# A twelve-layer decoder kernel on Trainium2: one attention layer rewritten as a flow over eight batches, and the order of projections and scores moved in seven others

## The chip, the cores and the metric

The kernel runs on one NeuronCore of a Trainium2 chip. The metric is the device time of one execution in microseconds. The engines are TensorE (PE; its weight loads are listed as PEld), VectorE (DVE), ScalarE (ACT), GpSimd (POOL) and SyncE (SP), which here only starts DMAs. Each runs its own list of instructions in order and waits for others by semaphores.

## The reference

The input is x, 8 batches of 256 tokens of width 256, and a context of 192 wide tokens. Four decoder layers follow, each of three parts (self-attention, cross-attention, feed-forward), so twelve stages, numbered 0 to 11. Every stage is `x = x + part(layernorm(x))`. Stage 3 is the one that is rewritten:

```python
def _L1_attn_ref(x, ln_w, ln_b, qkv_w, qkv_b, out_w, out_b):       # x is already layernorm(x)
    var = jnp.mean(jnp.square(x - mu), axis=-1, keepdims=True)
    h = (x - mu) / jnp.sqrt(var + EPS_LN) * ln_w + ln_b            # a second, inner layernorm
    qkv = (h @ qkv_w.T + qkv_b).reshape(B, N, 3, 16, 16)
    q, k, v = (jnp.transpose(qkv[:, :, i], (0, 2, 1, 3)) for i in range(3))
    q = q / jnp.maximum(jnp.linalg.norm(q, axis=-1, keepdims=True), 1e-12)
    k = k / jnp.maximum(jnp.linalg.norm(k, axis=-1, keepdims=True), 1e-12)
    attn = jax.nn.softmax(jnp.einsum('bhqd,bhkd->bhqk', q, k) * 4.0, axis=-1)
    out = jnp.einsum('bhqk,bhkd->bhqd', attn, v)                   # 16 heads of width 16
    return x + out.reshape(B, N, D) @ out_w.T + out_b
```

The other attention stages are plain softmax attention: 0 (16 heads of 16, causal with a window of 128), 1 (8 heads of 32 over the context), 4 and 7 (16 heads of 64 over the context), 5 (on selected tokens), 6 (16 heads of 16), 9 (16 heads of 64, causal) and 10 (8 heads of 64 over the context). Stage 2 is a mixer, 8 and 11 are mixtures of experts.

## The kernel before, in words

x stays on the chip in `k.X`. The stages follow each other with a barrier between them. All matrices are f32, and the trace shows each f32 matmul as two instructions, so x8 in a row of the trace is four matmuls; a transpose is one instruction. Three schemes matter here.

**`attention` (stage 3, and 5).** A loop over four pairs of batches. In each pass the whole pair is projected first: `L856` gives q and k (512 wide), `L860` gives v, DVE adds the bias (`L1032`), ACT squares (`L751`), DVE sums the squares per head (`L1039`), takes the inverse root in eleven small steps (`inverse_root`) and multiplies (`L1054`), and PE transposes the result (`L842`). Then come 16 steps of two heads (`direct_tensor`, `direct_scalar`, `direct_vector`): scores (`L523`), Exp without a maximum, since the normalised products are bounded (`L573`), and values (`L559`), whose block of weights carries ones beside v, so that the sums of the softmax come out with the values. `L533` moves those sums to the right rows, and DVE divides. Nothing of the next pair's projection is done during the steps. The inner layernorm is computed from `k.h` anew (`inner_norm`).

**`fours` (stages 0, 1 and 6).** One flow over eight batches; a step g is four heads, `NSU` steps make a batch (4 in stages 0 and 6, 2 in stage 1). PE in step g: four heads of scores (`L1808`, after the mask `L1802` in stage 0), transposes of the probabilities of heads 2 and 3 of step g-1 (`L1786`), items of the first half slot, values of step g-1 (`L1833`), transposes of heads 0 and 1 of step g, items of the second half slot. An item is one projection of another batch: hT (transposed input, `L1606`), k, q (`L1616`), v (`L1621`), o (output, `L1627`). All items after the first batch go through PSUM bank 7, so each waits until the one before it has been copied out, by ACT (hT, k, q) or DVE (v, o). DVE takes the maxima (`L1865`), ACT the Exps (`L1766`), and both copy the transposed probabilities to `PT` (`L1887`, `L1892`; `L1752`, `L1770`). The class `Fours` lists the half slots.

**`flow` (stages 4, 7, 9 and 10).** The same with two heads a step: scores (`L1397`), transposes of step g-1 (`L1410`), first-half items, values of step g-1 (`L1425`), second-half items; here items rotate through three banks. Items are `L1247`, `L1253`, `L1260`, `L1265` and `L1270` for hT, q, k, v and o. The class `Flow` spreads them over the half slots of a batch, 16 of them (8 in stage 10).

## Time and profile before

| | |
|---|---|
| runs shown | 3577.2, 3572.19 and 3577.57 us, median 3577.2 us |
| profiled execution, its own time | 3577.09 us |
| its span, first to last instruction | 3575.3 us |
| busy: PE, DVE, ACT, POOL | 85%, 51%, 40%, 6% of the span |
| mean granted TensorE clock | 0.906 of full speed |

The span is the time between the first and the last instruction in the profiled execution; 1.8 us of its time lie outside. Busy shares are means over stages that differ widely, so what a change in one stage is worth has to be read from that stage. A granted clock of 1.00 is 2.4 GHz, 0.50 is 1.2 GHz; a stretch with a value between them has parts at both.

### The profile page before, as it was taken

What the parts mean: (1) busy time and instruction counts of PE and PEld (TensorE: products, weight loads), DVE (VectorE), ACT (ScalarE), POOL (GpSimd) and SP (SyncE); (2) the same over time, 40 slices, a digit from 0 to 9 for tenths busy, and PEclk for the clock granted to TensorE, in tenths of its full rate; (3) what the DMA queues carried; (4) which work ended last, traced back from release to release, by engine and by line L of the source; (5) the groups of instructions that cost most, each with busy time, mean ns of one, the idle gap of its engine ahead of it and who ended that gap; (6) DMA issues with size and microseconds to landing.
All of it is one profiled execution on the core that took longest, in us unless ns stands there. A gap on an engine that the chain in (4) does not pass through costs nothing. (4 is left out here: it accounts for less than half of the span.)

```text
span 3575.3 us, 48738 instructions
## 1 busy us (share of the span) xinstructions
PE 3034.0 (85%) x17468; PEld 2037.6 (57%) x17468; DVE 1821.4 (51%) x4633; ACT 1443.5 (40%) x4832; POOL 216.9 (6%) x286
## 2 busy tenths in 40 slices
PE   7878757788999978788889999898999999953993
PEld 5655534445666654456666666754666666642662
DVE  5655675543555644446645566255555646650002
ACT  5756523323544533248844455100444535510110
POOL 1000000100000000000000000000000000013003
PEclk9999978868999995569999999998999999966997
DMA  1000010000000000010000000500000000041112
GB/s 51 2 17 10 21 49 0 0 0 20 3 6 5 1 15 0 0 49 1 2 31 5 5 3 1 212 0 25 1 1 1 1 9 8 5 188 49 59 59 82
DMA packets 23560, 89.20 MB, mean 25 GB/s; under 512 B 2542, under 2 KB 17101, under 8 KB 19904
## 3 DMA queue, kind: packets, MB, share of 16 engines
q1 hardware_dynamic: 20288, 79.04, 5.8%
q0 software_dynamic: 3072, 7.50, 0.7%
q8 instruction: 125, 2.05, 0.2%
q14 instruction: 75, 0.61, 0.1%
HBM read 72.74 MB, written 14.68 MB: 24 GB/s over the span
## 5 line engine op out<-in xcount | busy, mean ns | idle before, releaser
L1365 ACT ACTIVATE Pb<-ps,nm 128x256 f32<-128x256 f32 (+1 forms) x896 | 397.9, 463 | 5.9 <-DVE nm L1451 4.7
L1357 ACT ACTIVATE PT<-ps 128x512 f32<-128x512 f32 (+1 forms) x224 | 127.1, 567 | 443.7 <-PE ps L1410 443.7
L1766 ACT ACTIVATE Pb<-ps,nm 128x256 f32<-128x256 f32 (+1 forms) x640 | 280.9, 469 | 15.7 <-DVE nm L1865 11.3
L1451 DVE TENSOR_REDUCE nm<-ps 128x2 f32<-128x512 f32 x320 | 205.8, 685 | 115.9 <-PE ps L1397 115.9
L1425 PE MATMUL ps<-PT,work 128*64 128x256 f32 (+1 forms) x1792 | 229.2, 376 | 37.1 <-DVE PT L1457 33.0
L1397 PE MATMUL ps<-work 64*128 64x256 f32 (+1 forms) x1792 | 240.6, 387 | 3.5 <-ACT Pb L1365 3.5
L1410 PE MATMUL ps<-ident,Pb 128*128 128x128 f32 x1664 | 230.7, 280 | 10.6 <-DVE Pb L1473 9.7
L1253 PE MATMUL ps<-hT,arena 128*128 128x256 f32 x896 | 221.9, 394 | 0.2 <-ACT hT L1295 0.2
L1410 PEld LDWEIGHTS ps<-ident,Pb 128*128 128x128 f32 x1664 | 178.0, 141 | 73.8 <-issue 33.5
L1397 PEld LDWEIGHTS ps<-work 64*128 64x128 f32 x1792 | 154.5, 186 | 106.6 <-issue 86.4
L1270 PE MATMUL ps<-arena,work 128*128 128x256 f32 x896 | 203.5, 380 | 2.3 <-ACT work L1373 2.3
L1473 DVE TENSOR_TENSOR Pb<-Pb,rs 128x1024 f32<-128x1024 f32 x160 | 196.0, 1225 | 5.5
L1425 PEld LDWEIGHTS ps<-PT,work 128*64 128x64 f32 x1792 | 112.2, 136 | 149.6 <-issue 119.6
L1365 ACT ACTIVATION_READ_ACCUMULATOR Pb<-ps,nm 128x1 f32 x896 | 190.0, 212 | 0.0
L1253 PEld LDWEIGHTS ps<-hT,arena 128*128 128x128 f32 x896 | 167.5, 196 | 36.0 <-issue 14.2
L1270 PEld LDWEIGHTS ps<-arena,work 128*128 128x128 f32 x896 | 166.9, 190 | 27.2 <-issue 6.0
L1786 PE MATMUL ps<-ident,Pb 128*128 128x128 f32 x1152 | 161.8, 282 | 8.7 <-ACT Pb L1766 8.7
L1265 PE MATMUL ps<-arena,cT 96*128 96x512 f32 x320 | 154.0, 607 | 0.0
L1865 DVE TENSOR_REDUCE nm<-ps 128x2 f32<-128x512 f32 x192 | 124.0, 675 | 57.2 <-PE ps L1808 57.2
L1260 PE MATMUL ps<-cT,arena 96*128 96x256 f32 x640 | 152.5, 383 | 0.0
L1786 PEld LDWEIGHTS ps<-ident,Pb 128*128 128x128 f32 x1152 | 128.0, 143 | 39.9 <-issue 28.2
L1295 ACT ACTIVATE work<-ps 128x512 f32<-128x512 f32 x154 | 93.3, 606 | 139.7 <-PE ps L1265 85.0
(322 smaller groups left out, 5118.3 us busy)
## 6 DMA issues: line engine op xcount, KB each, us to landing
work<-moe SPq DMA_DIRECT2D x10, 2048.0 KB, 27.4
arena<-moe SPq DMA_DIRECT2D x6, 2048.0 KB, 13.4
arena<-w SPq DMA_DIRECT2D x2, 4224.0 KB, 13.6
cT<-ctxT SPq DMA_DIRECT2D x32, 192.0 KB, 2.9
arena<-w SPq DMA_DIRECT2D x1, 4096.0 KB, 12.7
xb<-work SPq DMA_DIRECT2D x2, 2048.0 KB, 9.1
Pb<-xb SPq DMA_DIRECT2D x8, 512.0 KB, 4.8
arena<-w SPq DMA_DIRECT2D x2, 1282.0 KB, 5.3
```

The costliest lines, as they stand in the source:

```text
L1253: i = nc.tensor.matmul(out[:, x * S:(x + 1) * S], wq[:, m, (c + x) * P:(c + x + 1) * P], k.hT[:, m, a * S:(a + 1) * S], start=m == 0, stop ...
L1260: i = nc.tensor.matmul(out[:, x * S:(x + 1) * S], wk[:, m, (c + x) * P:(c + x + 1) * P], kv_in[0:kr, m, a * S:(a + 1) * S], start=m == 0, ...
L1265: i = nc.tensor.matmul(out, kv_in[0:kr, m, a * S + t * P:a * S + (t + 1) * P], wv[:, m, c0:c0 + BANK], start=m == 0, stop=m == KD - 1)
L1270: i = nc.tensor.matmul(out[:, 0:D], OT[u % 4][:, m, c * P:(c + 1) * P], wo[:, m, :], start=m == 0, stop=m == L.NC - 1)
L1365: nc.scalar.activation(probs(g, j, qt), k.ps[:, j, lo:hi], ACT.Exp, bias=k.nm[:, g % 16, m:m + 1], accum_out=k.sums[:, g % 16, m:m + 1]).t ...
L1397: m = nc.tensor.matmul(k.ps[:, j, lo:hi], QT[a][rows, i, qt * P:(qt + 1) * P], KT[a][rows, i, 0:hi - lo], start=not masked, stop=True, ski ...
L1410: m = nc.tensor.transpose(k.ps[:, 4 + j, n * P:(n + 1) * P], probs(s, j, qt)[:, kt * P:(kt + 1) * P], k.ident[:])
L1425: m = nc.tensor.matmul(k.ps[j * L.dh:(j + 1) * L.dh, 6, q0:S], V[u % 2][:, kt, (2 * i + j) * L.dh:(2 * i + j + 1) * L.dh], k.PT[:, s % 2, ...
L1451: m = nc.vector.tensor_reduce(k.nm[:, g % 16, 2 * j:2 * j + 2], src.rearrange("p (q n) -> p q n", q=2), AX.X, ALU.max, negate=True)
L1473: m = nc.vector.tensor_tensor(x, x, r.unsqueeze(2).to_broadcast([P, 4, S]), ALU.mult)
L1766: nc.scalar.activation(Pb[:, r, lo:hi], k.ps[:, r, lo:hi], ACT.Exp, bias=nm[:, g % 8, m:m + 1], accum_out=sums[:, g % 8, m:m + 1]).then_in ...
L1786: m = nc.tensor.transpose(k.ps[:, 4 + r % 2, n * P:(n + 1) * P], Pb[:, r, lo + kt * P:lo + (kt + 1) * P], k.ident[:])
```

## The change

Stage 3 leaves `attention` for a new function `direct`, a flow over eight batches with four heads a step, so 32 steps. In `direct` the inner layernorm is only a scale: the variance of a normalised row follows from the outer inverse deviation (`inner_root`, `inner_apply`), and no sums over the rows are taken again. Scores of four heads go to four banks, ACT takes two Exps of 1024 columns a step, values of four heads go to one bank. The finished chunk of heads is copied (`leaving`), transposed (`turning`), divided by its sums on DVE, transposed back (`returning`) and copied. Items are placed by the class `Direct`: in batch u the transposes qT and kT of batch u+1, its v, then hT and the two qk halves of batch u+2, and o of batch u-1.

In `Fours` hT moves to an earlier half slot and o to a first half. In stages 0 and 6 the scores of heads 0 and 1 of a step are issued at the end of the step before (`ahead`); in stage 1 they stay together. ACT copies first-half items before the fourth head's Exps instead of after them, and DVE copies `PT` 0 at the end of its step instead of before the items. In `Flow` the items of a batch are dealt evenly over its steps, the first of each step to the first half.

```diff
 class Flow:
-            slots = 2 * self.NSU
-            placed = [(x * slots // len(prep), 0, n, it) for n, (x, it) in enumerate(zip(range(len(prep)), prep))]
...
+            queue, plain = prep, len(prep)
+            for x, it in enumerate(late):
+                queue.insert(plain * (x + 2) // (len(late) + 2) + x, it)
+            for i in range(self.NSU):
+                share = queue[i * len(queue) // self.NSU:(i + 1) * len(queue) // self.NSU] if u >= 0 else ()
+                for x, it in enumerate(share):
+                    self.place(2 * (u * self.NSU + i) + (x > 0), it)
 class Fours:
+        self.ahead = () if self.NSU == 2 else (0, 1)
+        self.behind = range(len(self.ahead), 4)
...
-                for kind, v, slot in (("k", u + 1, 0), ("q", u + 1, 1 if self.NSU == 2 else 2),
-                                      ("v", u + 1, 2 if self.NSU == 2 else 4), ("o", u - 1, 2 * self.NSU - 1),
-                                      ("hT", u + 2, 2 * self.NSU - 1)):
+                where = (0, 1, 2, 3, 3) if self.NSU == 2 else (0, 2, 4, 3, 6)
+                for (kind, v), slot in zip((("k", u + 1), ("q", u + 1), ("v", u + 1), ("hT", u + 2), ("o", u - 1)), where):
 def fours, scalar
-                        if r == 3 and ended:
-                            values(act, ended)
+                        if r == 3:
+                            if ended:
+                                values(act, ended)
+                            for n in F_.slot(g, 0):
+                                scalar_item(act, n)
 def fours, tensor
+            def scores(g, heads):
...
+                if g:
+                    pe.wait_ge(k.probs_ready, 8 * (g - 1) + 2 * (heads[-1] + 1))
...
             for g in range(GT + 1):
+                scores(g, F_.behind)
...
                     for r in (0, 1):
                         transpose_probs(g, r)
+                    if F_.ahead:
+                        scores(g + 1, F_.ahead)
 def fours, vector
-                    dve.wait_ge(k.pT_ready, 4 * g + 1)
-                    nc.vector.tensor_copy(PT[:, 0, 0:used], k.ps[:, 4, 0:used]).then_inc(k.pT_copied_v, 1)
...
                 for n in F_.slot(g, 1):
                     vector_item(dve, n)
+                if g < GT:
+                    dve.wait_ge(k.pT_ready, 4 * g + 1)
+                    nc.vector.tensor_copy(PT[:, 0, 0:used], k.ps[:, 4, 0:used]).then_inc(k.pT_copied_v, 1)
+class Direct:
...
+                plan = [(2 * u * self.NSU + n, x) for n, x in enumerate((
+                    ("qT", u + 1, 0), ("kT", u + 1, 0), ("v", u + 1, 0), ("hT", u + 2, 0), ("qk", u + 2, 0),
+                    ("qk", u + 2, 1), ("o", u - 1, 0))) if 0 <= x[1] < B]
...
+def direct(k, layer):
...
+    def inner_root(dve, done):
...
+        nc.vector.tensor_tensor(tmp2, k.rstd[:], k.rstd[:], ALU.mult).then_inc(k.root_step, 1)
...
+        nc.vector.tensor_scalar(var2, tmp2, -EPS, 1.0 + EPS, ALU.mult, ALU.add).then_inc(k.root_step, 1)
...
+        inverse_root(k, dve, var2, rstd2, tmp2, done + 2)
...
+    def normalise(dve, u):
...
+        for t in range(2):
+            dve.wait_ge(k.squared, 2 * u + t + 1)
+            nc.vector.tensor_reduce(ss[:, 32 * t:32 * (t + 1)], sq[:, t, :].rearrange("p (j d) -> p j d", d=L.dh), AX.X,
+                                    ALU.add).then_inc(k.qk_step, 1)
...
+        inverse_root(k, dve, ss, inv, k.rt[:], base + 3, k.qk_step)
...
+            nc.vector.tensor_tensor(qkn[:, t, :].rearrange("p (j d) -> p j d", d=L.dh),
+                                    raw[:, t, :].rearrange("p (j d) -> p j d", d=L.dh), by,
+                                    ALU.mult).then_inc(k.qk_normed, 1)
...
+        elif kind in ("qT", "kT"):
+            pe.wait_ge(k.qk_normed, 2 * (u + 1))
...
+        @block.scalar
...
+            for g in range(GT + 1):
...
+                    for b in range(2):
+                        act.wait_ge(k.scores_ready, 4 * g + 2 * b + 2)
+                        nc.scalar.activation(E[g % 2][:, 2 * b:2 * b + 2, :], k.ps[:, 2 * b:2 * b + 2, :],
+                                             ACT.Exp).then_inc(k.probs_ready, 1)
...
+                if i == 3 and u + 2 < B:
+                    for t in range(2):
+                        square(act, u + 2, t)
...
+        @block.vector
...
+            for g in range(GT + 3):
+                u, i = divmod(g, NSU)
+                n = turning(g)
+                if n is not None:
...
+                    dve.wait_ge(k.r_ready, n + 1)
...
+                    if u % 2 and i == 3 and p < NPAIR:
+                        inner_root(dve, INNER + (ROOT + INNER) * (p - 1) + ROOT)
...
+                    if i == 3 and u + 2 < B:
+                        normalise(dve, u + 2)
```

**Stage 3 on PE.** Before, in the middle of a pass: steps of two heads, scores (`L523`) and values (`L559`) of two heads in turn, and nothing else between them.

```order
L842 MATMUL ps<-ident,work 128x128 x16
L523 MATMUL ps<-work 128x256 x8
L559 MATMUL ps<-PT,work 32x256 x4
L523 MATMUL ps<-work 128x256 x4
L559 MATMUL ps<-PT,work 32x256 x4
```

Now, from the last step of batch 1 to the second step of batch 2 (`L2266` scores of four heads, `L2108` o, `L2283` values, `L2293` turning, `L2102` qT and kT, `L2299` returning, `L2095` v):

```order
L2266 MATMUL ps<-work 128x256 x8
L2108 MATMUL ps<-arena,work 128x256 x4
L2283 MATMUL ps<-PT,work 32x256 x8
L2293 MATMUL ps<-ident,work 128x128 x4
L2266 MATMUL ps<-work 128x256 x8
L2102 MATMUL ps<-ident,work 128x128 x4
L2283 MATMUL ps<-Pb,work 32x256 x8
L2299 MATMUL ps<-ident,work 128x128 x2
L2102 MATMUL ps<-ident,work 128x128 x4
L2266 MATMUL ps<-work 128x256 x8
L2095 MATMUL ps<-arena,hT 128x256 x4
```

The transposes of q and k (the first `L2102`) stand right behind the first scores of a batch, and everything after them on PE stands behind their wait.

On DVE the same place, the last step of batch 1 (`L2322` and `L2326` divide the chunk that PE has turned, `L2150` adds o to x, `L2021` to `L323` are `inner_root`, whose repeats are left out, `L2051` begins `normalise` of batch 3, `L2061` ends it):

```order
L2322 RECIPROCAL sums<-ps 128x8 x2
L2326 TENSOR_TENSOR work<-ps,sums 128x4x16 x4
L2150 TENSOR_TENSOR X<-ps,X 128x512
L2021 TENSOR_TENSOR small<-rstd 128x4
L2023 TENSOR_SCALAR small<-small 128x4
...
L2051 TENSOR_REDUCE nm<-work 128x32 x2
L2054 TENSOR_SCALAR nm<-nm 128x64
...
L2061 TENSOR_TENSOR work<-work,rs 128x512 x2
```

`normalise` of a batch stands behind the division of a chunk that PE turns at the end of that step, and `qT` of the same batch is PE's second item of the next step.

**Stage 4 on PE, the last two steps of batch 1.** Before (`L1265` v, `L1247` hT, `L1253` q of the next batch):

```order
L1397 MATMUL ps<-work 128x256 x4
L1410 MATMUL ps<-ident,Pb 128x128 x8
L1265 MATMUL ps<-arena,cT 128x512 x2
L1425 MATMUL ps<-PT,work 64x256 x4
L1265 MATMUL ps<-arena,cT 128x512 x2
L1397 MATMUL ps<-work 128x256 x4
L1410 MATMUL ps<-ident,Pb 128x128 x8
L1425 MATMUL ps<-PT,work 64x256 x4
L1247 MATMUL ps<-ident,h 128x128 x4
```

Now (each line number is 9 higher):

```order
L1406 MATMUL ps<-work 128x256 x4
L1419 MATMUL ps<-ident,Pb 128x128 x8
L1274 MATMUL ps<-arena,cT 128x512 x2
L1434 MATMUL ps<-PT,work 64x256 x4
L1274 MATMUL ps<-arena,cT 128x512 x2
L1406 MATMUL ps<-work 128x256 x4
L1419 MATMUL ps<-ident,Pb 128x128 x8
L1274 MATMUL ps<-arena,cT 128x512 x2
L1434 MATMUL ps<-PT,work 64x256 x4
L1256 MATMUL ps<-ident,h 128x128 x4
```

The last step of the batch now has a projection between the transposes and the values.

**Stage 6 on PE, one step of a batch and the start of the next.** Before (`L1808` scores of four heads, `L1786` transposes, `L1616` q, `L1833` values):

```order
L1808 MATMUL ps<-work 128x256 x8
L1786 MATMUL ps<-ident,Pb 128x128 x8
L1616 MATMUL ps<-hT,arena 128x256 x4
L1833 MATMUL ps<-PT,work 32x256 x8
L1786 MATMUL ps<-ident,Pb 128x128 x8
```

Now (`L1820`, `L1798`, `L1626`, `L1852` are the same, `L1616` is hT):

```order
L1798 MATMUL ps<-ident,Pb 128x128 x8
L1626 MATMUL ps<-hT,arena 128x256 x4
L1852 MATMUL ps<-PT,work 32x256 x8
L1798 MATMUL ps<-ident,Pb 128x128 x8
L1820 MATMUL ps<-work 128x256 x4
L1616 MATMUL ps<-ident,h 128x128 x4
L1820 MATMUL ps<-work 128x256 x4
```

The scores of four heads are two groups of two heads, and hT stands between them in this step.

## Rows read from the trace of the kernel before

**Rows 1.** Windows, stages 3 and 4: length, busy of each engine (instructions), clock.

```profile
521.00:862.00 341.00, 267.50 (x1384) 152.65 (x1384) 165.53 (x452) 104.20 (x209) 34.71 (x44) 0.79 0.03 13
862.00:1316.00 454.00, 436.50 (x2464) 296.99 (x2464) 256.69 (x467) 216.30 (x710) 9.41 (x4) 0.99 0.02 7
```

**Rows 2.** Timeline of PE, stage 3: start, us, line, tiles, xcount, idle before.

```profile
553.78 3.57 PE L842 MATMUL ps<-ident,work 128*128 128x128 f32 x16 [9.18 <-DVE work L1054]
...
561.42 1.13 PE L523 MATMUL ps<-work 32*128 32x256 f32 x8
562.49 1.06 PE L559 MATMUL ps<-PT,work 128*32 128x256 f32 x8
```

**Rows 3.** Timeline of PE, stage 6: one item, then parts of one step.

```profile
1642.96 1.89 PE L1616 MATMUL ps<-hT,arena 128*128 128x256 f32 x8
...
1647.61 1.15 PE L1808 MATMUL ps<-work 32*128 32x256 f32 x16 [0.51 <-ACT Pb L1766]
1648.68 1.09 PE L1786 MATMUL ps<-ident,Pb 128*128 128x128 f32 x8
...
1651.44 1.07 PE L1833 MATMUL ps<-PT,work 128*32 128x256 f32 x16
```

**Rows 4.** Timeline of PE, stage 4.

```profile
1041.17 1.13 PE L1397 MATMUL ps<-work 64*128 64x256 f32 x8
...
1044.32 1.08 PE L1425 MATMUL ps<-PT,work 128*64 128x256 f32 x8 [0.99 <-DVE PT L1457]
...
1079.63 1.98 PE L1265 MATMUL ps<-arena,cT 96*128 96x512 f32 x4
```

**Rows 5.** Timeline of ACT, stage 3: two Exps of 512 columns.

```profile
562.65 1.09 ACT L573 ACTIVATE PT<-ps 128x512 f32<-128x512 f32 x2 [1.28 <-PE ps L523]
```

**Rows 6.** Timeline of DVE: normalising in stage 3, a small reciprocal in stage 1.

```profile
539.14 0.69 DVE L1039 TENSOR_REDUCE nm<-Pb 128x32 f32<-128x512 f32 x1 [0.69 <-ACT Pb L751]
539.87 0.20 DVE L1046 TENSOR_SCALAR nm<-nm 128x64 f32<-128x64 f32 x1
...
542.89 1.29 DVE L1054 TENSOR_TENSOR work<-PT,rs 128x512 f32<-128x512 f32 x2
...
286.60 0.19 DVE L1881 RECIPROCAL rs<-sums 128x8 f32<-128x8 f32 x1
```

**Rows 7.** Windows, stage 3: idle and busy PE with its clock.

```profile
547.00:553.80 6.80, 0.02 (x1) 0.05 (x1) 5.73 (x15) 1.77 (x9) 3.35 (x8) 0.50 0.00 0
553.80:557.00 3.20, 3.20 (x15) 3.20 (x16) 1.24 (x2) 1.65 (x3) 0.00 (x0) 0.50 0.00 0
557.00:597.00 40.00, 38.89 (x279) 21.36 (x277) 17.04 (x50) 19.23 (x37) 0.00 (x0) 1.00 0.00 1
...
720.00:754.00 34.00, 34.00 (x137) 15.65 (x136) 4.51 (x9) 9.85 (x19) 0.00 (x0) 0.50 0.00 0
```

**Rows 8.** Waits of PE in stage 4, steady part: total us, times, longest.

```profile
PE ps L1425 <- DVE PT L1457: 9.6, 10, 1.0
```

**Rows 9.** Waits of PE in stage 10, steady part.

```profile
PE ps L1425 <- DVE PT L1457: 4.2, 5, 1.0
```

**Rows 10.** Waits of PE in stage 1, six batches (288 to 412 us).

```profile
PE ps L1616 <- ACT work L1642: 10.4, 6, 1.7
PE ps L1627 <- DVE work L1667: 7.7, 6, 1.3
PE ps L1606 <- DVE X L1662: 4.3, 5, 0.9
```

**Rows 11.** Windows, steady parts of stages 0 and 6.

```profile
32.00:230.00 198.00, 169.45 (x1683) 122.47 (x1683) 126.35 (x435) 147.48 (x597) 14.97 (x33) 0.98 0.01 2
1590.00:1800.00 210.00, 181.96 (x1704) 130.21 (x1703) 144.12 (x321) 169.57 (x608) 14.96 (x33) 0.99 0.01 1
```

**Rows 12.** Timeline of PE: masked scores, four heads in stage 0, two in stage 9.

```profile
94.05 0.94 PE L1808 MATMUL ps<-work 32*128 32x256 f32 x16
...
2602.69 0.92 PE L1397 MATMUL ps<-work 64*128 64x256 f32 x8
```

More of the change, by code:

```diff
@@ L49, in __init__ @@
         self.parts = 2 if dh == 16 else 1
-        fours = dh == 16 and not normed and not selected
-        self.order = [2 * g + j for j in range(2) for g in range(4)] if dh == 16 and not fours else list(range(self.per))
+        self.order = [2 * g + j for j in range(2) for g in range(4)] if selected else list(range(self.per))
         self.rows = max(dh, 32)
@@ L1121, in __init__ @@
         self.at = {}
[L1122 to L1123 removed]
+        self.turn = 0
         for u in range(-1, B):
@@ L1159, in __init__, with place @@
             self.items.append(("o", B - 1, q, "v"))
+    def place(self, slot, item):
+        kind, u, c = item
+        engine = "v"
+        if kind != "o":
+            engine = "aav"[self.turn % 3]
+            self.turn += 1
+        self.at.setdefault(slot, []).append(len(self.items))
+        self.items.append((kind, u, c, engine))
     def slot(self, g, half):
@@ L1788, in transpose_probs @@
                 m.then_inc(k.pT_ready, 1)
+            def scores(g, heads):
+                if g == GT:
+                    return
+                u, i = divmod(g, NSU)
+                a = u % 2
+                if i == 0 and heads[0] == 0:
+                    copies(pe, F_.ends("qk", u))
+                if g:
+                    pe.wait_ge(k.probs_ready, 8 * (g - 1) + 2 * (heads[-1] + 1))
+                if masked:
+                    for r in heads:
+                        nc.tensor.matmul(k.ps[:, r, 0:used], k.identb[:], k.triangle[L.mask][:],
+                                         start=True, stop=False, skip_group_check=True)
+                for qt in (1, 0):
+                    lo, hi = columns(qt)
+                    for r in heads:
+                        rows = slice(32 * r, 32 * (r + 1))
+                        m = nc.tensor.matmul(k.ps[:, r, lo:hi], QT[a][rows, i, qt * P:(qt + 1) * P],
+                                             KT[a][rows, i // parts, 0:hi - lo], start=not masked, stop=True,
+                                             skip_group_check=masked)
+                        if qt == 0:
+                            m.then_inc(k.scores_ready, 1)
```

419 lines of the change are left out of this document (361 added, 58 removed).

## The prediction

> **What bounds the kernel now.** I read the windows by stage first, then PE's waits within each stage that the change touches, then the timelines. PE is the busiest engine in nearly all of them, but the stages differ. Stage 3 takes 341 us with PE busy 267.5 us at a clock of 0.79, stage 4 takes 454 us with PE busy 436.5 us at 0.99 [rows 1]. So stage 3 has 73 us of idle PE and much of its work at half clock, and stage 4 (like 7 and 9, its kind) has next to nothing to give. In stage 3 the reader should see two things. In each pass PE stands still while DVE normalises q and k: 9.18 us before the transposes `L842` [rows 2]. And a step of two heads costs 1.13 us for scores and 1.06 for values [rows 2], while in stage 6 four heads cost 1.15 and 1.07 [rows 3]: heads in four row or column groups of the array run side by side, and stage 3 uses two groups at a time. The steady parts of stages 0 and 6 leave PE idle for 28.6 and 28.0 us [rows 11].
>
> **Stage 3, the new sum.** The trace has no `direct`, but every operation has a near relative. At full clock, from starts in a row: scores of four heads 1.07, values 1.05, a projection of four matmuls of 256 columns 1.85 [rows 3]; a qk half, two matmuls of 512 columns, 1.9 [rows 4]; eight transposes 1.0, so four 0.5 and two 0.27 [rows 3]. Two Exps of 1024 columns are four of 512, 2.2 us a step [rows 5].
>
> PE's list for one batch, from the qT transposes on (moment Q): qT 0.5, values 1.05, returning 0.27, kT 0.5, together 2.3; step 1: scores 1.07, v 1.85, values 1.05, turning 0.5, hT 0.5, together 5.0; step 2: scores, qk, values, returning, qk, 6.2; step 3: scores, o, values, turning, 4.5. That is 18.0 us from Q to the end of turning in step 3 (moment T). ACT's Exps fit under it.
>
> At T the path leaves PE. DVE's division in step 3 waits for PE's turning, and `normalise` of the batch that comes two later stands behind it, while PE's qT of that same batch is the second thing in the next step. DVE from T to Q: two reciprocals and four small multiplications at about 0.19, 1.15; adding o, half of 1.29, 0.65; two sums of squares 1.3; the maximum and eleven root steps 3.0 (539.87 to 542.89); two multiplications 1.3 [rows 6]. Together 7.4 us, of which PE covers 1.07 with the next scores; the rest is a stall. The squares on ACT end about at T, under the division. Where batch u is odd and not the last such (1 and 3), `inner_root` stands in front too: thirteen small steps at 0.2, so 10.0. Queued behind PE's wait are the values, the transposes and the next scores, so everything waits.
>
> So four batches of 25.4 and two of 28.0 us, 157.6. Ahead of the first Q: `inner_root` 2.9, scaling h 1.6, eight transposes at half clock 2, a block boundary 1, then DVE's outer statistics and second root 6.8, q and k bias 1.3, `normalise` of batch 0 5.6, transposes, two qk halves and bias 6.5, `normalise` of batch 1 5.9: 33.6 us in all. After the last Q: batch 6 without projections of its own 14.3, batch 7 and the chain of copy, turn, divide, return, o 21.3, the boundary 2.0: 37.6. `inner_apply` on ACT stands before an Exp in batches 0, 2 and 4, 0.8 each. Sum 231 us at full clock.
>
> **The clock.** Each stall is long enough to lower it: in 547.0 to 553.8, with PE idle, it was 0.50, stayed 0.50 for 3.2 us of busy PE, and was 1.00 from 557 on [rows 7]. That costs 1.6 us of work after a stall. But in the third pass PE worked without a gap from 720 to 754 at 0.50 [rows 7], which cost 17 us. Three passes of four were like the first. I take 2.5 us for each of seven stalls, between 1.6 and 17, near the common case: 17.5 us. Stage 3: 249, against 341: **minus 92**.
>
> The Trainium skill (TensorE: Matmul & The Clock Gate, Part 1 on the clock gate) says the throttled state is the default and that activity releases it. By that the common case would hold at every stall and the time come out some 6 us lower; the window 720 to 754, busy throughout at 0.50, does not agree.
>
> **Stages 4, 7, 9, 10.** A step with no item between transposes and values waits 0.99 us for `PT` [rows 4]; ten such waits, 9.6 us, in stage 4 [rows 8]. Eight of them go, since every step but two of the last batch now has a first-half item of 1.85 us to cover the copy: 7.7 us, three times, and 5 in stage 10 (4.2 and some neighbours) [rows 9]. PE's work is the same. Bounds 0 and -33; I take **minus 28**, near the whole, since the cover is twice the wait.
>
> **Stage 1.** q waited 1.7 us for bank 7 because ACT copied k after the fourth head's Exps and the `PT` copy (about 1.4 us); now it copies before them. o and hT waited 1.3 and 0.9 [rows 10]; with hT first, ACT's copy takes the place of DVE's addition. On the other side DVE's `PT` 0 copy now stands behind the o item, and the next transposes wait some 0.35 us for it. Net 2.3 us a batch, seven and a half batches: **minus 17**. Bounds: -28 (all these waits) and 0.
>
> **Stages 0 and 6.** Scores issued two heads early hide the wait for Exps, but two heads cost PE as much as four: 1.13 us for two [rows 2, 4], 1.15 for four [rows 3]; masked, 0.92 for two and 0.94 for four [rows 12]. So each step gains a group: 32 times 1.07, 34 us, in stage 6, and 32 times 0.86, 27.5, in stage 0. Against it stands all the idle time, 28.6 of 198 and 28.0 of 210 us, scaled to the eight batches 31 and 30 [rows 11]. New waits remain: heads 2 and 3 of the next step wait for the fourth head's Exps, which now stand behind ACT's copy of k or q; I put 0.35 us twice a batch, 5 in all. Sum 61.5 + 5 - 61, **plus 5**. Bounds: +61 if the old waits stay, -30 if heads 2 and 3 overlap heads 0 and 1 across the step boundary, where nothing stands between; neither end has a row, and the middle is where PE is simply full.
>
> **Sum.** -92 -28 -17 +5 is -132. The profiled execution took 3577.1 us (span 3575.3), the median of the runs is 3577.2, so no correction: **3445 us**.
>
> **Rivals.**
>
> *The stall is hidden.* If DVE finished `normalise` before PE's qT, stage 3 would be bound by PE: six stalls of 6.3 and two `inner_root` less, 43 us, and most of the clock term with it: about 190, and 3386 us. For it: DVE idles some 3 us before T. Against: the order on DVE puts the division first. 0.10.
>
> *The half clock holds.* As in 720 to 754 [rows 7], through all of stage 3: PE's 18 us double in six batches, with ends and start 140 us more, stage 3 at 371 and the time 3567; in a batch or two, 3465 to 3500. For it: one pass in four. Against: `direct` mixes in full-height matmuls and uses four groups. 0.14 for more than two batches.
>
> *Stages 0 and 6 keep their waits.* Half or all of the +61: 3475 to 3501. 0.08.
>
> *The placement gains nothing* in stages 1, 4, 7, 9, 10, because DVE or ACT come late in the new order: 3470 to 3490. 0.06.
>
> *Slower: the groups do not run side by side in `direct`.* Then sixteen matmuls of 0.46 us a step [rows 3] instead of 1.07 and 1.05: 5.1 us more, 32 steps, 162 us; stage 3 at 411 and the time 3607. It decides from about 4.1 us a step. Against it are the same shapes in stage 6. 0.03.
>
> **Chances and range.** The forecast has 0.59, with 3420 to 3470 as its own range (the clock from 1.6 us to about 5 a stall, stages 0 and 6 within 15 us either way). A difference within 0.2%, 7 us, is what a measurement of this kernel can't tell from none. Faster 0.95; same 0.02 (the half clock held throughout and the placement failing too); slower 0.03. The range 3395 to 3520 leaves out the hidden stall, the upper part of the held clock, and the slow rival, about 0.2.
>
> **What would show it.** Stage 3 in about 249 us, with PE idle for 5 to 9 us once a batch before the qT transposes, released by DVE's last multiplication of `normalise`, and that multiplication ending 7 to 10 us after PE's last turning. Scores of four heads at about 1.07 us spacing. In stage 4 the waits of values for `PT` down to one or two. In stages 0 and 6 PE's idle time down and its busy time up by as much. In stage 1 a batch in 18.3 instead of 20.6 us. The prediction is wrong if stage 3 shows no such stall, if long busy windows there stand at 0.50, or if stages 0 and 6 move by more than 15 us.

## The result

The changed kernel needs 3448.67 us (median of four runs, 3447.3 to 3451.03) against 3574.72 us for the kernel before on the same chip: a ratio of 0.9646, with a 95% interval of 0.9633 to 0.9659. The forecast was 3445 us. The profiled execution took 3447.3 us, with a span of 3445.5 us.

Stage by stage the trace answers to the terms of the sum. A stage is measured here from PE's first instruction in it to PE's first instruction of the next, in both traces in the same way; the other four stages are 2, 5, 8 and 11, whose code is the same.

| stage | before, us | after, us | difference | forecast |
|---|---|---|---|---|
| 3 (`direct`) | 335.4 | 243.2 | -92.2 | -92 |
| 4, 7, 9, 10 (`flow`) | 460.2, 455.5, 432.3, 247.0 | 451.7, 447.8, 425.6, 241.8 | -28.1 | -28 |
| 1 (`fours`, two steps) | 179.1 | 169.0 | -10.1 | -17 |
| 0 and 6 (`fours`, four steps) | 234.5, 244.2 | 234.9, 246.8 | +3.1 | +5 |
| the other four | 971.1 | 968.7 | -2.5 | 0 |
| span | 3575.3 | 3445.5 | -129.8 | -132 |

These are the windows of stages 3 and 4 after, with the columns of [rows 1] (length, busy of PE, PEld, DVE, ACT, POOL with instructions, clock, DMA):

```profile
518.00:761.00 243.00, 174.40 (x1408) 101.38 (x1408) 116.78 (x408) 107.78 (x172) 32.27 (x40) 0.85 0.03 10
761.00:1213.00 452.00, 435.01 (x2465) 295.11 (x2466) 261.01 (x482) 215.75 (x711) 9.41 (x4) 0.99 0.03 10
```

In stage 3 PE is busy for 93 us less. Not all of that is the four groups of the array that work side by side: PE worked 96 us at a granted clock of 0.50 before and 42 after, which cost 48 and 21 us of full speed, so some 27 of the 93 are clock. PE is idle for 69 us, as long as before (68 us, counted from PE's first instruction as here; the 73 us in the window of [rows 1] begin 6.7 us earlier). The reader is to see where that idle time lies. This is PE at the end of batch 1, step 3 (turning `L2293`, then the first scores of batch 2, `L2266`):

```profile
595.58 0.66 PE L2293 MATMUL ps<-ident,work 128*128 128x128 f32 x4
596.17 1.15 PE L2266 MATMUL ps<-work 32*128 32x256 f32 x16
605.99 1.09 PE L2102 MATMUL ps<-ident,work 128*128 128x128 f32 x4 [8.68 <-DVE work L2061]
607.01 1.93 PE L2283 MATMUL ps<-Pb,work 128*32 128x256 f32 x16
...
610.34 1.61 PE L2266 MATMUL ps<-work 32*128 32x256 f32 x16
611.88 1.99 PE L2095 MATMUL ps<-arena,hT 128*128 128x256 f32 x8
613.81 1.07 PE L2283 MATMUL ps<-PT,work 128*32 128x256 f32 x16
```

And this is DVE in the same microseconds:

```profile
596.28 0.28 DVE L2322 RECIPROCAL sums<-ps 128x8 f32<-128x8 f32 x2 [1.85 <-PE ps L2293]
596.52 0.61 DVE L2326 TENSOR_TENSOR work<-ps,sums 128x64 f32<-128x64 f32 x4
597.05 0.68 DVE L2150 TENSOR_TENSOR X<-ps,X 128x512 f32<-128x512 f32 x1
597.65 0.15 DVE L2021 TENSOR_TENSOR small<-rstd 128x4 f32<-128x4 f32 x1
...
600.22 1.28 DVE L2051 TENSOR_REDUCE nm<-work 128x32 f32<-128x512 f32 x2
...
604.55 1.29 DVE L2061 TENSOR_TENSOR work<-work,rs 128x512 f32<-128x512 f32 x2
```

From the end of the turning (596.24) to `qT` (605.99) are 9.75 us of DVE's chain, of which PE covers 1.07 with the scores; in the batches without `inner_root` they are 7.2. The forecast had 10.0 and 7.4. Scores of four heads take 1.15 us, as in stage 6 before [rows 3]. Behind the stall the same `L2283` takes 1.93 us where it takes 1.07 later, and the windows of the stall, of what follows and of the rest of the batch show why in the clock column (the seventh):

```profile
597.40:605.90 8.50, 0.00 (x0) 0.00 (x0) 7.55 (x30) 1.94 (x2) 0.00 (x0) 0.72 0.00 0
606.00:610.90 4.90, 4.90 (x30) 2.92 (x34) 0.88 (x2) 1.86 (x3) 0.00 (x0) 0.50 0.01 3
611.00:627.50 16.50, 15.79 (x138) 9.05 (x134) 4.07 (x15) 10.50 (x19) 1.70 (x4) 0.99 0.00 1
```

4.9 us of busy PE at half clock are 2.45 us of lost work; the forecast took 2.5 for each stall. Behind the seven stalls of these batches (the first ends at 552.08) the half clock held for 3.5 to 5.3 us. PE's waits from the first `qT` of batch 0 to the end of stage 3 (total us, times, longest) name nothing else of size:

```profile
PE ps L2102 <- DVE work L2061: 45.4, 7, 8.7
PE ps L2266 <- ACT PT L2232: 2.2, 3, 0.7
```

In stage 4 the wait of the values for `PT`, ten times 0.99 us in [rows 8], is down to two:

```profile
PE ps L1434 <- DVE PT L1466: 2.0, 2, 1.0
```

In stages 0 and 6 the steady windows, which answer to [rows 11], show PE busy for 21 and 19 us more in the same length, and idle for 7 and 9 us:

```profile
32.00:230.00 198.00, 190.80 (x1664) 137.92 (x1664) 126.07 (x428) 145.45 (x589) 14.39 (x31) 0.99 0.01 2
...
1478.00:1688.00 210.00, 200.99 (x1684) 144.64 (x1686) 142.54 (x314) 166.26 (x594) 14.95 (x33) 0.98 0.01 1
```

So far the difference of each kind of stage stands as forecast but that of stage 1.

### The profile page after: what moved, and what is told of

The parts are those of the page before. It is cut to its first block and busy times, and to the rows that moved or that the text cites. A ratio compares the mean times of both kernels' runs of the same rounds, so it can differ in the third digit from the quotient of the medians.

```text
span 3445.5 us, 48587 instructions
## 1 busy us (share of the span) xinstructions
PE 2980.5 (87%) x17492; PEld 2012.0 (58%) x17492; DVE 1781.3 (52%) x4602; ACT 1446.5 (42%) x4799; POOL 216.0 (6%) x284
## 5 line engine op out<-in xcount | busy, mean ns | idle before, releaser
L1779 ACT ACTIVATE Pb<-ps,nm 128x256 f32<-128x256 f32 (+1 forms) x640 | 282.0, 468 | 15.6 <-DVE nm L1886 11.3
L1460 DVE TENSOR_REDUCE nm<-ps 128x2 f32<-128x512 f32 x320 | 205.6, 684 | 111.6 <-PE ps L1406 111.4
L1279 PEld LDWEIGHTS ps<-arena,work 128*128 128x128 f32 x896 | 165.4, 190 | 33.6 <-issue 13.2
L1798 PE MATMUL ps<-ident,Pb 128*128 128x128 f32 x1152 | 160.6, 281 | 17.0 <-DVE PT L1926 9.0
L1798 PEld LDWEIGHTS ps<-ident,Pb 128*128 128x128 f32 x1152 | 126.8, 142 | 49.5 <-issue 37.4
L1820 PE MATMUL ps<-work 32*128 32x256 f32 (+1 forms) x1280 | 141.3, 386 | 4.6 <-ACT Pb L1779 4.3
```

The lines of the kernel that those rows point to most:

```text
L1279: i = nc.tensor.matmul(out[:, 0:D], OT[u % 4][:, m, c * P:(c + 1) * P], wo[:, m, :], start=m == 0, stop=m == L.NC - 1)
L1460: m = nc.vector.tensor_reduce(k.nm[:, g % 16, 2 * j:2 * j + 2], src.rearrange("p (q n) -> p q n", q=2), AX.X, ALU.max, negate=True)
L1779: nc.scalar.activation(Pb[:, r, lo:hi], k.ps[:, r, lo:hi], ACT.Exp, bias=nm[:, g % 8, m:m + 1], accum_out=sums[:, g % 8, m:m + 1]).then_in ...
L1798: m = nc.tensor.transpose(k.ps[:, 4 + r % 2, n * P:(n + 1) * P], Pb[:, r, lo + kt * P:lo + (kt + 1) * P], k.ident[:])
```

## The experiments

Stages with the same code differ from one kernel's profile to another's (stage 5 from 245.0 to 250.4; with the changed kernel's code stage 0 from 232.8 to 234.9, stage 1 from 169.0 to 170.7 and stage 3 from 243.1 to 245.4 us), so differences of two or three microseconds in one stage are not read below. The runs were made on several chips, on which the kernel before took 3572.1 to 3576.9 us, so two kernels' times are not read closer than about 5 us either; their ratios to the kernel before are.

**Direct alone.** The classes `Flow` and `Fours` and the function `fours` are those of before; `direct` stays.

> Stage 3 as in the changed kernel, the classes Flow and Fours and the function fours as before. The profile of the changed kernel gives stage 3, from its first instruction of PE to that of stage 4, 243.2 us against 335.4 before (minus 92.2), and the other stages together minus 37. If stages add up, as the sum of the prediction takes it, this kernel needs 3574.7 - 92 = 3482 us, within 5. The rival: the clock at the end of stage 3 or the buffers that it leaves carry over to later stages, so that part of the 37 comes from stage 3: then under 3475.

It took 3487.9 us, 0.9758 (0.9742 to 0.9775) of before: 89 us less, one microsecond outside the range. Its profile has stage 3 at 244.7, stage 4 at 459.5 and stage 1 at 179.0 us, as the one kernel or the other has them. The stages add up, and the rival falls.

**The transposes later.** The stall goes away if `qT` stands where DVE is done, unless something else on the chain is late too.

```diff
-                plan = [(2 * u * self.NSU + n, x) for n, x in enumerate((
-                    ("qT", u + 1, 0), ("kT", u + 1, 0), ("v", u + 1, 0), ("hT", u + 2, 0), ("qk", u + 2, 0),
-                    ("qk", u + 2, 1), ("o", u - 1, 0))) if 0 <= x[1] < B]
+                plan = [(2 * u * self.NSU + n, x) for n, x in (
+                    (1, ("v", u + 1, 0)), (3, ("hT", u + 2, 0)), (4, ("qk", u + 2, 0)), (5, ("qk", u + 2, 1)),
+                    (5, ("qT", u + 1, 0)), (5, ("kT", u + 1, 0)), (6, ("o", u - 1, 0))) if 0 <= x[1] < B]
```

> The changed kernel with one edit in stage 3: the transposes of q and k (qT, kT) stand behind the second qk half, in step 2 of a batch, instead of being PE's second thing in step 0; v moves up to step 0. Nothing is moved on DVE or ACT. My theory: the stall is a chain on DVE, and where the batch that begins is even (2 and 4) the same chain goes on to the scaled rows (inner root 2.6 us, normalise 5.6, copy 0.4, h 1.4, then 1.7 on ACT ahead of the next Exps), so there the wait moves to hT and to the scores of step 2 and stays near 8 us; where it is odd, or batch 6, only the turning of step 1 waits, for a copy behind normalise, 1.3 us in place of 6.1. Stage 3 about 243 - 28 = 215 us, the whole about 3421, range 3408 to 3432. The rival: only the place of qT matters and nothing else is late; then all 40.7 us of stalls and the half clock after them go, and the whole is 3395 to 3402.

It took 3422.8 us (0.9577, 0.9561 to 0.9593), with stage 3 at 220.1. PE's waits, which answer to those above, are two new ones: the turning `L2293` for the copy `L2334` that stands behind `normalise` on DVE, and hT (`L2085`) for ACT's scaled rows:

```profile
PE ps L2293 <- DVE work L2334: 16.0, 7, 4.5
PE ps L2085 <- ACT work L2034: 8.3, 3, 4.3
```

Half of the 45 us is gone and half has moved to the next readers of the same chain, as the theory said (where the batch that begins is odd, or 6, the turning waits 2.0 us and not 1.3).

**The whole chain moved.** To the later transposes come a new order on DVE and an earlier scaling on ACT.

```diff
-                    p = (u + 3) // 2
-                    if u % 2 and i < 3 and p <= NPAIR:
-                        outer_norm(dve, p, ((0,), (1, 2), (3, 4))[i])
-                    if u % 2 and i == 3 and p < NPAIR:
-                        inner_root(dve, INNER + (ROOT + INNER) * (p - 1) + ROOT)
-                    if u % 2 == 0 and i == 0:
-                        outer_norm(dve, u // 2 + 1, (5, 6))
-                    if i == 3 and u + 2 < B:
-                        normalise(dve, u + 2)
+                    p = u // 2 + 2
+                    if g == 0:
+                        outer_norm(dve, 1, (5, 6))
+                    if p <= NPAIR:
+                        if u % 2 == 0 and 1 <= i < 3:
+                            outer_norm(dve, p, ((0, 1, 2), (3, 4))[i - 1])
+                        if u % 2 and i == 1 and p < NPAIR:
+                            inner_root(dve, INNER + (ROOT + INNER) * (p - 1) + ROOT)
+                        if u % 2 and i == 2:
+                            outer_norm(dve, p, (5, 6))
+                    if i == 0 and 1 <= u < B - 1:
+                        normalise(dve, u + 1)
...
-                if i == 0 and u % 2 == 0 and u < B - 2:
-                    inner_apply(act, u // 2 + 1)
+                if g == 0:
+                    inner_apply(act, 1)
+                if i == 3 and u % 2 and u < B - 3:
+                    inner_apply(act, (u + 3) // 2)
```

> As the kernel with the late transposes, and on DVE normalise stands in step 0 of the next batch behind the copy of the returned chunk, the statistics and roots of the next pair of batches move to steps 1 and 2 of the even batch and steps 1 and 2 of the odd one, and ACT's scaling of the rows to step 3 of the odd one. My theory: then nothing on PE waits for that chain but in batch 0; six stalls (40.7 us) and the half clock behind each (2.5 us) go, and 0.5 us a batch comes for kT, which waits for a bank. Stage 3 about 190 to 197 us, the whole about 3400, range 3393 to 3412. The rival: a stage that is bound elsewhere (ACT busy 13 to 14 us, DVE up to 17.7 us in a batch of 20.3) takes new waits and stays above 3415.

It took 3406.7 us (0.9532, 0.9516 to 0.9548), inside the range but 7 us above the middle, with stage 3 at 203.4, above the 190 to 197 that I had put down for it. The largest wait left was one that I had not foreseen: PE's returning `L2301` waited for the division `L2328`, 2.7 us at a time.

```profile
PE ps L2301 <- DVE work L2328: 9.4, 5, 2.7
```

DVE was late there because two small steps of `normalise`, which took 0.23 us at 572 us in the changed kernel's trace, took ten times as long:

```profile
577.70 2.27 DVE L318 TENSOR_TENSOR rt<-rs 128x64 f32<-128x64 f32 x1
580.01 2.41 DVE L320 SCALAR_TENSOR_TENSOR rt<-rt,nm 128x64 f32<-128x64 f32 x1
582.45 0.22 DVE L323 SCALAR_TENSOR_TENSOR rs<-rt,rs 128x64 f32<-128x64 f32 x1
```

POOL was adding h and the bias to x at that time, and each of the two steps ended just behind one of its instructions (DVE's at 579.97 and 582.42, POOL's at 579.89 and 582.34):

```profile
577.54 2.35 POOL L2204 TENSOR_TENSOR X<-X,h 128x1024 f32<-128x1024 f32 x1
579.97 2.37 POOL L2207 TENSOR_TENSOR X<-X,arena 128x1024 f32<-128x1024 f32 x1
```

The Trainium skill (SBUF — State Buffer, "SBUF: two separate sides") says that DVE and GpSimd share one pair of ports as an exclusive lock, which a DVE operation with two inputs in SBUF takes against a GpSimd operation that reads SBUF, and that the loser waits for the whole instruction. The rows agree, with 2.27 and 2.41 us against 2.35 and 2.37. The changed kernel pays for the same collision once, ahead of its first batch, where POOL ran the same two additions from 531.66 to 534.00 and from 534.08 to 536.41:

```profile
531.82 2.26 DVE L318 TENSOR_TENSOR rt<-rs 128x64 f32<-128x64 f32 x1
534.11 2.38 DVE L320 SCALAR_TENSOR_TENSOR rt<-rt,nm 128x64 f32<-128x64 f32 x1
```

**POOL's work moved away from it.** A second move, in the last lines of the diff, writes h of the second pair of batches ahead of `normalise` of batch 1.

```diff
-            for p in range(NPAIR):
-                if p:
-                    bias(2 * p - 1)
-                bias(2 * p)
-                residual(p)
+            residual(0)
+            bias(0)
+            bias(1)
+            residual(1)
+            for p in range(2, NPAIR):
+                bias(2 * p - 2)
+                residual(p)
+                bias(2 * p - 1)
+            bias(B - 2)
             bias(B - 1)
...
+            outer_norm(dve, 1, (5, 6))
             normalise(dve, 1)
...
-                    if g == 0:
-                        outer_norm(dve, 1, (5, 6))
```

> The kernel 'hidden' with two moves: POOL adds h to x (two instructions of 2.35 us) right after h is written instead of behind the bias of v, so away from normalise, and in the prologue h of the second pair is written ahead of normalise of batch 1. In 'hidden' two of normalise's small steps on DVE took 2.27 and 2.41 us instead of 0.23, just while POOL ran those two instructions, and PE waited 2.68 us for the division behind them in batches 1, 3 and 5. My theory: DVE's steps wait for POOL's instruction to end; with the two apart all small steps take 0.23, the three waits and the half clock behind them go (8 and 4 us), and the wait for h in batch 0 (5.4 us) as well: the whole about 3390, range 3384 to 3397. The rival: the two long steps have another cause, and stay where normalise is; then only the 5 us of batch 0 go, 3400 to 3403.

It took 3390.15 us (0.9492, 0.9477 to 0.9506), with stage 3 at 186.0. PE's wait for the division is down from 9.4 us, and that for h in batch 0 (`L2085`) from 4.3 to 0.3, so the 17 us are the gain of both moves and of the half clock behind the waits:

```profile
PE ps L2305 <- DVE work L2333: 1.3, 2, 1.0
```

Not all small steps are back at 0.23, as I had expected: those beside POOL's additions of 128 columns take 0.36 to 0.41, and one at 550.88, beside an addition of 1024 columns, still takes 2.27. But from 540 to 705 us no wait of PE for DVE is longer than 1.0 us. In 145 us from batch 0 to batch 6 PE is busy for 137 and the clock never falls:

```profile
545.00:690.00 145.00, 137.20 (x1317) 81.10 (x1317) 97.17 (x337) 101.58 (x158) 26.70 (x34) 1.00 0.01 2
```

**PE kept busy in the stall.** This one leaves the stalls and tests the clock by itself; the idle transposes write what `qT` overwrites.

```diff
         elif kind in ("qT", "kT"):
+            if kind == "qT" and u >= 2:
+                for _ in range(32 if u == 2 else 56 if u in (3, 5) else 40):
+                    nc.tensor.transpose(out[:, 0:P], k.ident[:], k.ident[:])
             pe.wait_ge(k.qk_normed, 2 * (u + 1))
```

> The changed kernel with idle transposes of the identity put into six of the stalls ahead of qT (32, 56, 40, 56, 40, 40 of them, into the bank that qT overwrites); they are left out of the result. The stalls stay as long as they are. My theory: PE then is idle for 1 to 2 us instead of 5 to 8.7, the clock stays at 1.00, and the work after each stall is 2.5 us shorter: six times, 15 us, the whole about 3434, range 3429 to 3440. The rival: what runs slow behind a stall does not hang on PE's having been idle (the half clock has its own times); then 3447 to 3455.

It took 3435.6 us (0.9619, 0.9604 to 0.9634), in the range. Stage 3 fell by 8.9 us to 234.3, so adding idle work made it shorter, though not by 15. (The times differ by 13 us; in the ratios to the kernel before on the same chip, 0.9646 and 0.9619, it is 10.) In four of the six stalls 1.3 to 1.5 us of idle time were left, and no half clock followed. In the other two, where 2.33 us were left, the work behind was slow again:

```profile
602.38 0.66 PE L2105 MATMUL ps<-ident,work 128*128 128x128 f32 x4 [2.33 <-DVE work L2061]
602.97 1.42 PE L2286 MATMUL ps<-Pb,work 128*32 128x256 f32 x16
```

The windows around that stall and of the last two batches show it in the clock:

```profile
602.00:607.00 5.00, 4.62 (x38) 3.04 (x42) 1.85 (x5) 1.86 (x3) 0.00 (x0) 0.66 0.02 3
675.00:740.00 65.00, 59.14 (x600) 38.64 (x596) 28.51 (x106) 35.25 (x50) 8.09 (x10) 1.00 0.01 2
```

In this kernel the half clock behind a stall hangs on PE's idle time, as the theory says. The 15 us that I had put on six stalls were too many: in the changed kernel's trace the half clock behind these six lasts 26.3 us together, worth 13, and this run leaves some 3 of them behind its two longest stalls, so about 10 were to be had and 8.9 came.

**No early scores.**

```diff
-        self.ahead = () if self.NSU == 2 else (0, 1)
+        self.ahead = ()
```

> The changed kernel with scores of all four heads issued together in stages 0 and 6 as well; the new places of the items stay. By my sum the two-head scores cost PE 61.5 us in both stages and hide the waits for Exps; the new places of hT and of the items hide the waits for PT and for hT. The rows of before put 23 us of the idle time in the steady parts on Exps and 30 us on PT and hT. So by that split the early scores lose: without them PE has some 60 us less to do, 25 us of waits for Exps come back and 5 us more, and the time falls by 25 us to about 3424, range 3415 to 3435. The rival: the waits hang together, and with the early scores gone all idle time of before (61 us) comes back: about the same time, 3444 to 3453.

It took 3457.2 us (0.9673, 0.9657 to 0.9689), 9 us above the changed kernel and 33 above my forecast, and above the rival's range too: stage 0 at 240.8 us, stage 6 at 247.2. So my account of these stages fell. PE's waits in the steady part of stage 0:

```profile
PE ps L1814 <- ACT Pb L1779: 22.3, 29, 2.0
PE ps L1616 <- ACT work L1657: 6.5, 6, 1.2
PE ps L1852 <- DVE PT L1908: 1.9, 2, 1.0
```

The waits for `PT` are away, as I said, but those for Exps are larger than before (13.9 us there), and hT waits for q's copy on ACT. Before I come to that, two edits undone by themselves:

**ACT's copies behind the Exps again**, with the early scores kept.

```diff
-                        if r == 3:
-                            if ended:
-                                values(act, ended)
-                            for n in F_.slot(g, 0):
-                                scalar_item(act, n)
+                        if r == 3 and ended:
+                            values(act, ended)
...
-                for n in F_.slot(g, 1):
-                    scalar_item(act, n)
+                for half in range(2):
+                    for n in F_.slot(g, half):
+                        scalar_item(act, n)
```

> The changed kernel with ACT's copies of first-half items in the function fours behind the fourth head's Exps, as before the change. By my account this edit is what took away the 1.7 us that q waited for bank 7 in each batch of stage 1, so stage 1 grows by 10 to 13 us from 169.0; in stages 0 and 6 the Exps of the fourth head come 0.6 us earlier and heads 2 and 3 of the next step wait less, minus 0 to 3 each. The whole 3454 to 3462. The rival: stage 1's gain is from the places of hT and o, and this edit does nothing there: 3443 to 3449.

It took 3476.3 us (0.9736, 0.9723 to 0.9749). Stage 1 is at 178.5 us, and q's wait is back to the tenth as it was in [rows 10]:

```profile
PE ps L1626 <- ACT work L1652: 10.4, 6, 1.7
```

So all of stage 1's gain is this edit. What I had not expected is the whole, 14 us above the range, and in it stage 6, at 260.3 us: hT waits 1.4 us a batch for q's copy, and five of the six windows of 30 us from 1500 to 1680 show the clock at 0.89 to 0.94, where those of the changed kernel have 1.00; two of them:

```profile
1560.00:1590.00 30.00, 28.14 (x211) 20.95 (x210) 18.13 (x37) 20.94 (x73) 1.06 (x4) 0.89 0.00 1
1590.00:1620.00 30.00, 27.39 (x227) 19.93 (x227) 19.45 (x52) 21.69 (x77) 3.39 (x5) 0.94 0.00 1
```

What lowered it is open: the wait for q's copy is new in this stage, but stage 1 of the same kernel has waits of 1.7 us and stands at 1.00.

**`PT` 0 ahead of the items again.** The two lines that copy `PT` 0 go back to where they were on DVE, behind the fourth maximum.

> The changed kernel with DVE's copy of PT 0 ahead of the items in the function fours, as before the change. Stage 1 shows two waits that hang on DVE: 0.47 us of the transposes for PT 0 behind the addition for o, once a batch, and 0.66 us of hT for v's copy. Undone, the first goes (minus 3.5 us) and the second grows, since v's copy then stands behind a copy that waits for PE (plus 5 to 8). So stage 1 plus 0 to 5, stages 0 and 6 minus 0 to 2 each; the whole 3447 to 3453. The rival: this edit is where the 7 us that stage 1 missed of the forecast went; then stage 1 falls by 5 or more and the whole is under 3444.

It took 3445.8 us (0.9647, 0.9633 to 0.9660), 1 us under the range. Stage 1 is at 172.2 (plus 3.2, or 1.5 to 2.4 against the other profiles of the same code), stages 0 and 6 at 232.2 and 244.7 (minus 2 or so, near what kernels differ by anyway). The place of this copy is not where stage 1's missing 7 us went.

**Both together**, `hidden2` with `PT` 0 first in stages 0 and 6:

> The kernel 'hidden2', and in stages 0 and 6 (not in stage 1) DVE's copy of PT 0 ahead of the items again. Run 'pt_first' had stage 0 at 232.2 and stage 6 at 244.7 us against 234.9 and 246.8, and lost 3.2 in stage 1; kept apart, the gains add to those of 'hidden2': 3390 - 5 = 3385, range 3381 to 3389. The rival: stages 0 and 6 are so full on PE that the copy's place is noise there; then 3388 to 3393.

It took 3386.8 us (0.9478, 0.9465 to 0.9491); the interval overlaps with that of `hidden2`, so whether the copy's place gains anything stays open.

**hT last, and ACT's order, without early scores.** The second theory of stages 0 and 6.

```diff
-        self.ahead = () if self.NSU == 2 else (0, 1)
+        self.ahead = ()
...
-                where = (0, 1, 2, 3, 3) if self.NSU == 2 else (0, 2, 4, 3, 6)
+                where = (0, 1, 2, 3, 3) if self.NSU == 2 else (0, 2, 4, 7, 6)
...
-                            for n in F_.slot(g, 0):
-                                scalar_item(act, n)
+                            if NSU == 2:
+                                for n in F_.slot(g, 0):
+                                    scalar_item(act, n)
...
-                for n in F_.slot(g, 1):
-                    scalar_item(act, n)
+                for half in range(NSU == 2, 2):
+                    for n in F_.slot(g, half):
+                        scalar_item(act, n)
```

> The changed kernel with three edits in stages 0 and 6 alone: no early scores, ACT's copies of items behind the fourth head's Exps as before the change, and hT in the last half slot of a batch, behind o. The run without early scores had missed its forecast by 33 us: its Exps came later, since ACT copied k (0.83 us) and q (1.96 us) ahead of the fourth head's (waits of PE for Exps 22.3 us in the steady part against 13.9 before), and hT, right behind q in bank 7, waited 1.2 us for q's copy. My second theory: these two new waits are what the new places cost. With both out of the way the step of k waits 0.6 us for Exps and that of q 0.2, as before the change, and the waits for PT (0.93 a batch) and for o's addition (0.85) stay away: 1.8 us a batch under before, so stage 0 at 220 to 224 and stage 6 at 230 to 234 us. The whole 3423, range 3416 to 3432. The rival: PE, ACT and DVE wait for each other in a ring, and what one wait gives another takes; then stages 0 and 6 stay within 4 us of 234 and 245 and the whole is 3440 to 3452.

It took 3424.0 us (0.9573, 0.9538 to 0.9608): stage 0 at 218.8, stage 6 at 235.4, each about 1 us outside what I had put down for it. PE's waits in the steady part of stage 0 are those for Exps as before the change, and half of those for `PT`:

```profile
PE ps L1816 <- ACT Pb L1780: 14.5, 21, 1.1
PE ps L1854 <- DVE PT L1910: 4.6, 5, 1.1
```

What this run keeps of the change in stages 0 and 6 is o in a first half, DVE's copy of `PT` 0 at the end of its step, and the last piece of the outer normalisation on DVE one step earlier (`pieces` of `Fours`). Which of the three makes these stages shorter than before no run separates.

The same without the last two pieces of the diff, so that ACT copies ahead of the fourth head's Exps:

> As 'ht_last', but ACT copies the items ahead of the fourth head's Exps, as in the changed kernel. By the second theory the scores of all four heads then wait for the copy twice a batch, 0.75 us more in k's step and 1.3 in q's: 2 us a batch, 16 in each of the two stages, 3423 + 32 = 3455, range 3444 to 3465. If it is within 5 us of 'ht_last', the order on ACT costs nothing and hT's place was the whole loss.

It took 3464.9 us (0.9689, 0.9653 to 0.9725), 41 us more, with stages 0 and 6 at 241.5 and 254.3 and, in the steady part of stage 0, one large wait:

```profile
PE ps L1814 <- ACT Pb L1779: 30.1, 23, 2.0
```

It is 15.6 us above that of `ht_last`, close to the 16 that I had put down; the rest of the 23 in stage 0 comes with the clock, which in the window from 32 to 230 us is 0.97 here and 1.00 in `ht_last`. Against the run without early scores, from which this one differs only in hT's place, the stages are 1 and 7 us longer. So of the two new waits of the second theory ACT's order is shown to cost; hT behind q is not, and no run has it with ACT's old order and without early scores.

**The sum of what helped.** `hidden2` with the edits of `ht_last`.

> The kernel 'hidden2' with the three edits of 'ht_last'. Stages add up: 3390 - 25 = 3365, range 3357 to 3374. By the rival of 'ht_last' 3382 to 3393.

It took 3365.0 us, 0.9409 (0.9379 to 0.9439) of before and 84 us less than the changed kernel.

## Why the prediction was right, and where it was not

**Stage 3** came out by its steps: the 18 us of PE's list, DVE's chain of 7.4 and 10.0 us (7.2 and 9.75), stalls of 6.3 and 8.9 (6.1 and 8.7; the one in batch 1, 5.0), 1.8 to 2.7 us of clock behind each where the forecast had 2.5. That the sum met 249 us so closely is in part luck. Counted as the forecast did it, from DVE's first instruction at 512.13, the stage takes 249.1 us. But up to the `qT` in batch 0 it took 40.0 us where the forecast had 33.6, mostly for the 4.2 us that the two slow steps beside POOL added and 1.5 of two others beside POOL's memsets at 512.40 and 513.40, and from there to the `qT` in batch 6 168.1 where it had 175.0 (157.6, six times 2.5 and three times 0.8). The two errors cancel. The third run of moves shows the cause and not only the size: with the chain out of PE's way stage 3 is at 186 us, where the rival of the hidden stall had put it at about 190, and its time of 3386 was met by `hidden2` with 3390. That rival was right in its price, and wrong only in that the changed kernel's own order does not reach it; it took the moves of POOL's work and of h as well. Moving PE's transposes alone did not: the wait went to the next two readers of DVE's chain.

**The clock.** The rival of a half clock held through stage 3 did not come about; behind each stall PE worked 3.5 to 5.3 us at 0.50, and then the clock stood at 1.00 to the next one. The third pass of before, 34 us at 0.50 [rows 7], has no like in `direct`, and why it stayed low there is not settled.

**Stages 4, 7, 9 and 10** were right in mechanism and size: in stage 4 ten waits became two.

**Stage 1 is the term that was mis-sized**, 10 instead of 17. The step "o and hT waited 1.3 and 0.9; with hT first, ACT's copy takes the place of DVE's addition" took most of these waits away. (In stage 1 hT and o only change places in the batch's last half slot.) In the trace after, from 288 to 410 us, they are there under new names, 2.15 us a batch (0.69, 0.66, 0.47 and 0.33) where I had left 1.6. A batch takes 19.0 us instead of 20.7, where the forecast had 18.3 and 20.6:

```profile
PE ps L1637 <- ACT hT L1649: 3.4, 5, 0.7
PE ps L1616 <- DVE work L1677: 3.3, 5, 0.7
PE ps L1798 <- DVE PT L1926: 2.8, 6, 0.5
...
PE ps L1626 <- ACT work L1652: 2.0, 6, 0.3
```

Five items go through one bank in four half slots, so two of them always stand in a row and the second waits for a copy, in whichever order. The run with ACT's old order shows that q's 1.7 us were the whole gain. The 0.55 us a batch are some 4 of the 7 that are missing; another 1.8 lie at the end of the stage, where the last two o items stand 7.8 us apart and not 6.0 as before.

**Stages 0 and 6** have the right sum for a reason that holds only in half. PE's busy time in the two stages rose by 46 us where the forecast had 61.5, since neighbouring pairs overlap in part, and its idle time fell by 43 and not by 61. Both terms were too large by nearly as much, so that their difference came out is luck. The step "against it stands all the idle time" read the early scores as a trade with the waits of before. The runs show a trade with waits that the same change makes in part: without the early scores the two stages are 6 and 3 us longer than before, for ACT's copies ahead of the fourth head's Exps cost that much more than the new places save (hT behind q has a wait of its own, 1.2 us a batch, but moving hT last under that order of ACT's copies gains nothing). The early scores win back 6 us in stage 0 (240.8 to 234.9) and nothing clear in stage 6 (247.2 to 246.8), at the price of a full PE. Where all three are taken back, hT going last again, the two stages together are 24.5 us shorter than before. The edit that is worth 9 us in stage 1 (ACT's copy first) costs 23 and 19 us in stages 0 and 6 without early scores, because there the copy of q (1.96 us) delays the Exps for which all four heads' scores wait, and the clock falls at times behind these waits.

**The slow rival** is out by the rows of `L2266`: four heads in 1.15 us.

## What to carry to other kernels

When a stall sits at one instruction, list who else waits for the same chain before moving that instruction: half of the 45 us went to the next readers, and all of it went only when the chain itself was given another place and POOL's additions were kept away from it. An edit that helps a function in one stage can cost in another where the copy is longer or the wait stands elsewhere, so take the edits apart stage by stage even where the sum comes out as forecast. A full engine after a change is no proof that its new work was needed: in stages 0 and 6 PE was filled with work that hid waits which another order, that of `ht_last`, makes smaller.

## What the runs showed of the hardware that was not expected

A DVE step of 64 columns with both inputs in SBUF took 2.27 and 2.41 us instead of 0.23 while POOL ran instructions of 2.35 us, and one of four columns with one input, `L381`, took 1.48 us instead of 0.17 in the changed kernel's trace, ending with POOL's addition (588.32 and 588.29):

```profile
585.93 2.36 POOL L2204 TENSOR_TENSOR X<-X,h 128x1024 f32<-128x1024 f32 x1
586.84 1.48 DVE L381 TENSOR_SCALAR var<-mv 128x4 f32<-128x4 f32 x1
```

Adding 32 to 56 useless transposes to each of six stalls made stage 3 shorter by 9 us. And two pairs of heads whose scores stand next to each other share the array in part: 1.13 us for one pair that stands alone, 1.72 for two that are neighbours (stage 6 of the changed kernel), which is what the forecast's bounds had left open.

```profile
1572.09 1.13 PE L1820 MATMUL ps<-work 32*128 32x256 f32 x8
...
1580.19 1.72 PE L1820 MATMUL ps<-work 32*128 32x256 f32 x16
```
